# One-hot edge products in 4-byte floats: two weight parts and three products for a chunk of edges

## The diff under test

The one-hots become 4-byte floats of type fp32r. The weight is split into two fp32r parts instead of three bf16 parts: ScalarE writes the rounded high part, and VectorE subtracts it from the weight. For a chunk ScalarE scales one one-hot instead of two, GpSimd scales one as before, and TensorE makes three products instead of four, each with 125x125 weights and 220 moving columns. The iota that VectorE compares with stays bf16. In the opening, the first tile is normalised before the statistics of the second are taken, instead of after.

```diff
@@ -227,18 +227,18 @@
         e_int = columns(0, 2).bitcast(I32).rearrange("p (a c) -> p a c", a=2)
         e_f = columns(2, 2).rearrange("p (a c) -> p a c", a=2)
         e_w = columns(4)
-        w_part = columns(5, 3).rearrange("p (a c) -> p a c", a=3)
-        src_lo, s0, s1, s2, key0, key = (columns(8 + i) for i in range(6))
-        base_i = columns(14).bitcast(I32)
+        w_rest = columns(6)
+        s0, s1, s2, key, src_lo, key0 = (columns(i) for i in (7, 8, 9, 10, 0, 1))
+        base_i = columns(2).bitcast(I32)
+        w_high = own("w_high", o_f + 5 * CH, [128, CH])
         extremes = at(o_d, 2 * CH).rearrange("p (a c) -> p a c", a=2)
         reduced = at(o_d + 2 * CH, 2 * CH).rearrange("p (a c) -> p a c", a=2)
-        as_bf16 = at(o_d + 4 * CH, CH // 2).bitcast(BF16)
-        hot_words = 252 + NT * W // 2
-        o_hot = [o_e + 3 * D, o_e + 3 * D + hot_words, o_f + 15 * CH, o_f + 15 * CH + hot_words]
-        assert len(o_hot) == SLOTS and 2 * hot_words <= D and o_hot[3] + hot_words <= ARENA
-
-        lo_hot = [at(o, 252).bitcast(BF16).rearrange("p (a s) -> p a s", a=4) for o in o_hot]
-        win_hot = [at(o + 252, NT * W // 2).bitcast(BF16) for o in o_hot]
+        o_hot = [o_e + 3 * D, o_e + 3 * D + 384, o_f + 11 * CH, o_f + 11 * CH + 384]
+        o_win = [o_e + 3 * D + 768] + [o_f + 11 * CH + 768 + b * 224 for b in range(3)]
+        assert len(o_hot) == SLOTS and o_win[0] + NT * W <= o_f and o_win[3] + NT * W <= ARENA
+
+        lo_hot = [own(f"lo_hot{b}", o, [128, 3, 126]) for b, o in enumerate(o_hot)]
+        win_hot = [own(f"win_hot{b}", o, [128, NT * W]) for b, o in enumerate(o_win)]
 
 
 
@@ -367,8 +367,9 @@
         ld_wg = [sem("ld_wg0"), sem("ld_wg1")]
         ld_block = [sem("ld_block0"), sem("ld_block1")]
         consts = sem("consts")
-        matrices_zero, plain_ready, part01_ready, part2_ready, deg_rows = (
-            sem("matrices_zero"), sem("plain_ready"), sem("part01_ready"), sem("part2_ready"), sem("deg_rows"))
+        matrices_zero, plain_ready, high_ready, rest_ready, deg_rows = (
+            sem("matrices_zero"), sem("plain_ready"), sem("high_ready"), sem("rest_ready"), sem("deg_rows"))
+        w_high_set = sem("w_high_set")
 
         ln_var, ln_std, ln_step, ln_out = sem("ln_var"), sem("ln_std"), sem("ln_step"), sem("ln_out")
         turned, turned_out = sem("turned"), sem("turned_out")
@@ -537,9 +538,9 @@
                 with pool.Fori(0, CH - SLOTS + 1, SLOTS) as c:
                     for b in range(SLOTS):
                         pool.wait_ge(plain_ready, j * CH + c + b + 1)
-                        pool.tensor_tensor(lo_hot[b][:, 2, 0:TN], lo_hot[b][:, 3, 0:TN],
-                                           w_part[:, 2, bass.ds(c + b, 1)].to_broadcast([TN, TN]),
-                                           ALU.mult).then_inc(part2_ready, 1)
+                        pool.tensor_tensor(lo_hot[b][0:TN, 1, 0:TN], lo_hot[b][0:TN, 2, 0:TN].bitcast(F32),
+                                           w_rest[:, bass.ds(c + b, 1)].to_broadcast([TN, TN]),
+                                           ALU.mult).then_inc(rest_ready, 1)
 
             pool.wait_ge(edges_done, 1)
             pool.tensor_tensor(deg_sum_rows, counts[:, 0, 0:N], counts[:, 1, 0:N], ALU.add).then_inc(deg_rows, 1)
@@ -659,12 +660,14 @@
             def first_norms(t0, t1):
                 first_variance(t0)
                 for t in range(t0, t1):
-                    if t + 1 < t1:
+                    if t and t + 1 < t1:
                         first_variance(t + 1)
                     inverse_deviation(t, t % 2)
                     if t >= 2:
                         dve.wait_ge(turned, 2 * t - 2)
                     normalise(first_y[t % 2], xin[t % XIN], t % 2)
+                    if t == 0:
+                        first_variance(1)
 
             first_norms(0, EARLY)
 
@@ -678,14 +681,8 @@
             then(dve.tensor_scalar(s2, s1, -MAGIC, None, ALU.add))
             then(dve.scalar_tensor_tensor(src_lo, s2, -float(TN), e_f[:, 0, :], ALU.mult, ALU.add))
             then(dve.tensor_scalar(key0, s2, float(W), 1.0, ALU.mult, ALU.add))
-            rest = e_w
-            for p in range(3):
-                then(dve.tensor_copy(as_bf16, rest))
-                then(dve.tensor_copy(w_part[:, p, :], as_bf16))
-                if p < 2:
-                    left = [s0, s1][p]
-                    then(dve.tensor_tensor(left, rest, w_part[:, p, :], ALU.subtract))
-                    rest = left
+            dve.wait_ge(w_high_set, 1)
+            then(dve.tensor_tensor(w_rest, e_w, w_high[0:TN, :].bitcast(F32), ALU.subtract))
 
             dve.wait_ge(prep_max, 1)
             then(dve.tensor_tensor(s0, reduced[:, 0, :], reduced[:, 1, :], ALU.add))
@@ -701,9 +698,9 @@
 
             def hots(c, b):
 
-                dve.tensor_scalar(lo_hot[b][:, 3, 0:TN], iota[0:TN, 0:TN], src_lo[:, bass.ds(c, 1)], None,
+                dve.tensor_scalar(lo_hot[b][0:TN, 2, 0:TN], iota[0:TN, 0:TN], src_lo[:, bass.ds(c, 1)], None,
                                   ALU.is_equal).then_inc(plain_ready, 1)
-                dve.tensor_scalar(win_hot[b], iota[0:TN, :], key[:, bass.ds(c, 1)], None,
+                dve.tensor_scalar(win_hot[b][0:TN, :], iota[0:TN, :], key[:, bass.ds(c, 1)], None,
                                   ALU.is_equal).then_inc(hot_ready, 1)
 
             start_regs = [dve.alloc_register(f"start{b}") for b in range(STARTS)]
@@ -1178,10 +1175,8 @@
 
             def weigh(c, b, i):
                 act.wait_ge(plain_ready, i + 1)
-                for p in range(2):
-                    last = act.activation(lo_hot[b][:, p, 0:TN], lo_hot[b][:, 3, 0:TN], ACT.Copy,
-                                          scale=w_part[:, p, bass.ds(c, 1)])
-                last.then_inc(part01_ready, 1)
+                act.activation(lo_hot[b][0:TN, 0, 0:TN], lo_hot[b][0:TN, 2, 0:TN].bitcast(F32), ACT.Copy,
+                               scale=w_high[0:TN, bass.ds(c, 1)].bitcast(F32)).then_inc(high_ready, 1)
 
             def group_out(n):
                 act.wait_ge(mm, n + 1)
@@ -1206,6 +1201,9 @@
                     zero(*ROOT_ZEROS[2])
                 for half in range(2):
                     turned_copy(t, half, (4 if t >= EARLY else 0) + 2 * (t % 2) + half)
+                if t + 1 == EARLY:
+                    act.wait_ge(ld_edges, 3 * LANDED)
+                    act.activation(w_high[0:TN, :], e_w, ACT.Copy).then_inc(w_high_set, 1)
                 zero(*ZEROS_AT.get(t, (0, 0)))
                 for c in WEIGH_AT.get(t, ()):
                     weigh(c, c, c)
@@ -1508,13 +1506,13 @@
             pe.wait_ge(consts, 8)
 
             def chunk_product(b, i):
-                pe.wait_ge(part01_ready, i + 1)
-                pe.wait_ge(part2_ready, i + 1)
+                pe.wait_ge(high_ready, i + 1)
+                pe.wait_ge(rest_ready, i + 1)
                 pe.wait_ge(hot_ready, i + 1)
-                for p in range(3):
-                    pe.matmul(bank(4 + b, NT * W), lo_hot[b][:, p, 0:TN], win_hot[b],
-                              start=(p == 0), stop=(p == 2), skip_group_check=True)
-                pe.matmul(bank(4 + b, NT * W, TN, NT * W), lo_hot[b][:, 3, 0:TN], win_hot[b],
+                for p in range(2):
+                    pe.matmul(bank(4 + b, NT * W), lo_hot[b][0:TN, p, 0:TN], win_hot[b][0:TN, :],
+                              start=(p == 0), stop=(p == 1), skip_group_check=True)
+                pe.matmul(bank(4 + b, NT * W, TN, NT * W), lo_hot[b][0:TN, 2, 0:TN], win_hot[b][0:TN, :],
                           start=False, stop=True, skip_group_check=True).then_inc(chunk_sum, 1)
 
             def dense_product(i):
```

## The computation

```python
h = jax.nn.sigmoid(x @ wenc.T + benc)          # x: layer norm of the input, 1250 x 1024
h2 = h @ conv_weight
msgs = h2[src] * edge_weight[:, None]
agg = jax.ops.segment_sum(msgs, dst, num_segments=x.shape[0])
hout = agg + h @ lin_weight.T
```

```python
deg = jax.ops.segment_sum(jnp.ones_like(col, x1.dtype), col, num_segments=n)
msg = norm[:, None] * alpha * x_j
agg = jax.ops.segment_sum(msg, col, num_segments=n)
```

## Where the time went without the edit

| | |
|---|---|
| time, median of 3 runs | 1139.21 us |
| the profiled execution: its own time, and its span | 1139.51 us, 1137.7 us |
| TensorE busy (matmuls) | 1105.1 us, 97% of the span |
| VectorE, ScalarE, GpSimd busy | 726.1, 540.5, 429.0 us |
| chain that ended last, by engine | TensorE 85%, VectorE 8%, ScalarE 3% |
| TensorE and VectorE busy, 43 to 124 us (chunks beside encoder products) | 80.81 and 69.82 of 81.00 us |
| TensorE and VectorE busy, 125 to 213 us (chunks beside the next layers) | 88.00 and 68.49 of 88.00 us |

### Profiler output for the unedited kernel

One profiled execution on the slowest core, in us unless ns is written; L12 is line 12 of the kernel. 1 busy time (PEld: TensorE's weight loads), 2 busy tenths in 40 slices (PEclk: granted clock), 3 DMA queues, 4 the chain that ended last, 5 costly groups with the idle time before them and its releaser, 6 DMA issues.

```text
span 1137.7 us, 15388 instructions
## 1 busy us (share of the span) xinstructions
PE 1105.1 (97%) x5156; PEld 818.2 (72%) x5156; DVE 726.1 (64%) x1445; ACT 540.5 (48%) x1026; POOL 429.0 (38%) x394
## 2 busy tenths in 40 slices
PE   5999999999999999999999999999999999999998
PEld 3566555655577655568877778777789987789986
DVE  7888877866679877776585884856432366432232
ACT  8766666622148610254553644546553433653310
POOL 2133333392248011154453543574333323333331
PEclk9999999999999999999999999999999999999999
DMA  9100101062035300010000000001122222222226
GB/s 243 54 1 1 36 1 38 4 180 73 1 114 161 102 1 1 19 55 1 1 19 1 1 1 1 1 19 37 37 75 75 74 75 74 75 75 75 75 74 199
DMA packets 32268, 61.13 MB, mean 54 GB/s; under 512 B 2667, under 2 KB 21450, under 8 KB 32195
## 3 DMA queue, kind: packets, MB, share of 16 engines
q1 hardware_dynamic: 32195, 60.18, 17.6%
HBM read 55.06 MB, written 5.12 MB: 53 GB/s over the span
## 4 chain that ended last, share of the span: by engine, by line
PE 85%; DVE 8%; ACT 3%; issue 2%; POOL 1%; DMA 0%; DVEq 0%; SPq 0%; ACTq 0%
PE ps L1732 21%; PE ps L1778 18%; PE ps L1797 10%; PE ps L1597 8%; PE ps L1651 6%; PE ps L1531 5%; PE ps L1515 4%; PE ps L1543 3%; PE ps L1550 3%; PE ps L1642 3%; PE ps L1504 2%; PE ps L1628 1%; DVE arena_high L645 1%; PE ps L1517 1%; DVE st L627 1%
## 5 line engine op out<-in xcount | busy, mean ns | idle before, releaser
L587 POOL TENSOR_TENSOR w_lo<-w_raw,w_hi 128x1024 fp32r<-128x1024 f32 x48 | 115.4, 2403 | 208.7 <-ACT w_hi L1326 206.6
L582 POOL TENSOR_TENSOR m_lo<-m_scratch,m_hi 125x500 fp32r<-125x500 f32 (+1 forms) x120 | 137.5, 1155 | 145.3 <-ACT m_hi L1336 145.3
L1732 PE MATMUL ps<-g_hi,m_hi 125*125 125x512 f32 x400 | 160.2, 400 | 2.2 <-DVE state L966 2.2
L1732 PE MATMUL ps<-g_lo,m_hi 125*125 125x512 f32 x400 | 158.2, 395 | 0.0
L1732 PE MATMUL ps<-g_hi,m_lo 125*125 125x512 f32 x400 | 157.8, 394 | 0.0
L1182 ACT ACTIVATE arena_high<-arena_high 125x125 bf16<-125x125 bf16 x320 | 109.7, 394 | 44.1 <-DVE arena_high L704 40.9
L1778 PE MATMUL ps<-w_hi,x_hi 128*125 128x512 f32 x320 | 126.6, 396 | 1.1 <-DVE x_lo L1079 1.1
L1778 PE MATMUL ps<-w_hi,x_lo 128*125 128x512 f32 x320 | 126.1, 394 | 0.0
L1778 PE MATMUL ps<-w_lo,x_hi 128*125 128x512 f32 x320 | 126.0, 394 | 0.0
L1336 ACT ACTIVATE m_hi<-m_scratch 125x500 fp32r<-125x500 f32 (+1 forms) x120 | 66.3, 553 | 122.6 <-PE ps L1732 77.2
L721 DVE TENSOR_TENSOR arena_low<-ps,arena_low 125x440 f32 x160 | 98.6, 616 | 31.6 <-PE ps L1517 23.7
(11 more groups left out here) (183 smaller groups left out, 2185.6 us busy)
## 6 DMA issues: line engine op xcount, KB each, us to landing
w_raw<-in_W_ffn SPq DMA_DIRECT2D x48, 512.0 KB, 3.4
arena_high<-in_x SPq DMA_DIRECT2D x10, 448.0 KB
arena_high<-in_rhs SPq DMA_DIRECT2D x8, 512.0 KB, 3.6
arena_low<-in_rhs SPq DMA_DIRECT2D x8, 512.0 KB, 4.0
arena_low<-in_x SPq DMA_DIRECT2D x7, 448.0 KB
out_x<-arena_low SPq DMA_DIRECT2D x1, 2240.0 KB
arena_low<-in_W SPq DMA_DIRECT2D x1, 2048.0 KB, 9.2
arena_high<-in_wenc_t SPq DMA_DIRECT2D x4, 500.0 KB, 9.4
```

The costliest lines, as they stand in the source:

```text
L582: pool.tensor_tensor(m_lo[0:TN, p % RING, m], m_scratch[0:TN, p % RING, m], m_hi[0:TN, p % RING, m].bitcast(F32), ALU.subtract).then_inc(l ...
L587: pool.tensor_tensor(split_view(w_lo[b][:]), raw_view(w_raw[raw][:]), split_view(w_hi[b][:].bitcast(F32)), ALU.subtract).then_inc(w_lo_set, 1)
L1732: last = pe.matmul(bank(t % ACCS), lhs[0:TN, slot, m], rhs_s[0:TN, s, :], start=(s == 0 and i == 0), stop=(s == NT - 1 and i == 2))
```

## A guess before measuring

The prediction took TensorE to set the pace where the change acts, with VectorE close behind. From 1139.2 us it took 12 us for the chunks and 1.5 us for the weight split and moved norm: 1126 us, range 1121 to 1150.

## On the chip

Faster: a run takes 0.91% less time than it did.

The changed kernel takes 1130.23 us (median of 5 runs, 1129.08 to 1131.29) against 1140.06 us for the kernel before (median of 5 runs in the same sitting): 9.8 us less, a ratio of 0.9909 with a 95% interval of 0.9891 to 0.9927. The profiled execution took 1130.57 us.

What follows compares the result with a forecast made beforehand.

Steps and rivals of the forecast that it cites:

- the mechanism that the forecast named: Chunks beside encoder products: TensorE sets the pace, and making three products instead of four shortens the cadence from 1.09 to 1.02 us.
- price of a product: Chunk products on TensorE: 0.46 ns a column gives 0.10 us per 220-column fp32r product, 0.30 a chunk, 0.075 less.
- milder loss: Chunk products: loading 4-byte weights sets a floor of 0.134 us each, three take 0.40 us, about 1142 us; slower overall 0.40.
- the new cadence: Chunks beside encoder products: 1.02 us each, with VectorE just inside it although 4-byte one-hots cost under 0.1 us more.
- predicted saving of 12 us: Chunk products: 0.075 us less for each of 160 chunks, all on the path if VectorE keeps up.
- The opening: Ahead of the chunks: seven small VectorE passes of the weight split go; 1.5 us saved, with the moved norm in it.
- The strongest way to the other side: Chunk products: 220-column fp32r falls back to fp32 pace, three take 1.14 us, kernel about 1260 us; slower overall 0.40.

## Afterwards

### Why the prediction was right

The prediction was 1126 us, with a range of 1121 to 1150 and a chance of 0.53 for faster. The measured 1130.23 us lies in the range and on that side, and what carried it is the mechanism that the forecast named. Its price of a product came close by luck, and it gave the 20 last chunks a gain that they do not have.

**The main cause.** The changed kernel is 9.8 us faster (1130.23 against 1140.06) because TensorE, which paces 140 of the 160 chunks, makes three products for a chunk instead of four, 0.32 us instead of 0.376. With three products the old bf16 form alone took 1127.21 us, though ScalarE's work and the opening were unchanged; with four products the new 4-byte form took 1145.95 us. One product fewer is thus worth about 13 us. The 4-byte operands take 3 us of it back by the times with three products (1130.23 against 1127.21), and 6 us with four. These times hold the scatter of the opening too. From the first window addition to the last, where the chunks run, the 4-byte form is 4.8 us longer with three products (172.6 against 167.8 us) and 7.3 us with four (188.2 against 180.9).

**The price of a product, mis-sized.** The prediction took 0.10 us for an fp32r product of 220 columns from the rate of the 312- and 314-column ones (0.46 ns a column), and so 0.075 us saved for a chunk. The product takes 0.107 us, and the saving is 0.063 us in the encoder's stretch (78.63 to 74.08 us over 72 chunks) and 0.064 us in the next (83.64 to 79.27 over 68). The step that failed is the scaling by columns. With one of the three products cut to 110 columns, the chunks behind the encoder still came every 1.17 us and the time was 1130.44 us (one run): a load of 125 columns of 4-byte weights, one about every 0.11 us, is what the products wait for. That 0.10 us came so near is luck, since a rate by columns gives 0.05 us for the halved product.

The prediction had such a floor as its milder loss, at 0.134 us, and so 1142 us. The kind was right and the size was misread. The 0.134 us is the 1.07 us of eight turning products, from the first start to the last end, divided by eight; it counts the last product to its end, though the next instruction's weights are being loaded by then. The trace of the kernel before shows the distance itself (timelines, 44.1 to 45.4 us and 257 to 261 us; start us, us):

```profile
44.24 0.84 PEld L1504 LDWEIGHTS ps<-ident,arena_high 125*128 125x128 f32 x8 [0.42 <-DVE arena_high L645]
45.05 0.34 PEld L1515 LDWEIGHTS ps<-arena_high 125*125 125x125 bf16 x3
...
257.70 2.24 PE L1584 MATMUL ps<-ones,arena_high 125*125 125x1 f32 x20
259.80 2.02 PE L1597 MATMUL ps<-arena_low 125*125 125x500 f32 x3
```

The eight loads of the turning products, 128 columns of 4-byte weights each, take 0.81 us until the next load starts, 0.10 us each. Twenty records of plain fp32 products with a single moving column (ten products, two records each) take 2.10 us, 0.105 us each. At that distance three products take 0.30 to 0.32 us, and 0.32 was measured: the row that gave the loss, read by starts, gives the gain.

The Trainium skill, on its page "TensorE: Matmul & The Clock Gate", section "LDWEIGHTS (loading the stationary operand)", puts a weight load at its number of columns divided by 1.2, in ns; as an estimate by that, 125 columns take 104 ns. The 0.107 us of the 4-byte products agrees within 3%. The bf16 products of the same 125 weight columns followed each other at 0.094 us, which is under it, so for them the measurement decides against the rule.

**VectorE, right but for the last chunks.** The prediction held that 4-byte one-hots cost VectorE under 0.1 us a chunk and that it would stay just inside the new cadence. They cost 0.084 us (272 to 327 ns and 251 to 280 ns). With the low part's product left out the chunks beside the encoder stopped at 0.96 us: that is VectorE's own need, inside 1.03. The predicted saving of 12 us counted all 160 chunks, however, and in the last 18 steps, mostly beside 250-column dense products, VectorE already set the pace before, at 0.87 us. There the change cost 0.69 us (16.81 to 17.50), since the pace became 0.96. That this pace is VectorE's shows in two runs: with one bf16 product fewer the same steps took 16.53 us, and with two 4-byte products instead of three 17.25 us.

The Trainium skill's page "VectorE: DVE Perf Modes", section "Side-by-side: where the cycles go for N=2048 bf16", gives four elements a cycle in the fastest mode of 16-bit passes and two in the mode open to others, at 0.96 GHz. As an estimate by that, 220 elements would cost 57 ns more and 125 elements 33; the trace has 55 and 29.

**The opening, not settled.** 1.5 us were counted for the shorter weight split (eight small VectorE passes go and one comes) and the moved norm. The first addition came 0.85 us earlier, but executions with the same opening differ by 2.2 us among themselves (43.94 to 46.15 us), and with the moved norm undone the time was 1130.75 us, the same within the spread. No run shows the 1.5 us.

**The strongest way to the other side** was that fp32r products of 220 columns fall back to the pace of plain fp32 products, 0.38 us each and about 1260 us in all. They take 0.107 us.

**The sum by stretches:** -0.85 at the first addition, -4.55 beside the encoder, -0.06 between, -4.37 beside the next layers, +0.69 at the end: the last addition starts 9.14 us earlier, and nothing behind it changed (910.9 and 911.1 us). The forecast of 1126 us was 4 us too low. Of the saving that it counted, 1.6 us are missing in the 140 chunks that TensorE paces, by the price of a product; 2.1 us in the other 20, where 1.5 us were counted and 0.6 lost; and 0.65 us in the opening of this execution.

### What to carry to other kernels

Trading a product for wider operands pays only by what a product costs in the new type at its own width: a rate read from wider products of that type misses the floor that the weight loads set. Here the wider type took back 3 us of the 13 by the times and 5 us in the chunk stage. One run with three products in the old type, and one with four in the new, separated the count from the type. To read such a floor from a trace, take the distance between starts in a long row of equal products; the length of a short row divided by its count holds the end of the last one. When the pacing engine is relieved, look in each stretch at the engine behind it, and count the gain only for the steps that the first one paces.

### What had not been expected of the hardware

The width of a narrow 4-byte product can be free: with 125 columns of weights, one of three fp32r products cut from 220 to 110 moving columns took no less of TensorE's time (0.32 us for the three either way), and the records of plain fp32 products with one moving column still started 0.105 us apart. Loads of the same 125 columns in bf16 did not hold the products to that pace (0.094 us each at 220 columns).
